# First part of a fused S4 and feed-forward kernel: kernel folds moved from VectorE to ScalarE and GpSimd, row-edge stages kept in PSUM for the first group, and other instruction orders

## The diff under test

- The folds of the taps into `em1` and `em3`: ScalarE writes every scaled term (24 in place of 12), the second and third into spare room in `xr` and `xo`, and GpSimd adds them up; VectorE's `further_terms` are gone.
- For edge group 0, `edge_ve1`, `edge_ve2` and `edge_ve3` write their product in place in PSUM, and read it from there; `edge_double_first` on ScalarE reads PSUM too. The other groups keep the SBUF tile `et`.
- The sums and vectors of the state (`state_sum`, `state_vectors`) stand ahead of the wait for the styles; their last part is `state_halves`, behind `resolvents`.
- `blurs(1)` is cut in two, and the copy out of K stands between its halves; `scaled3(2)` and `transposed` stand ahead of it. `edge_ve3` stands ahead of `layer0(1)`, `edge_ve0` ahead of `through(0, 1)`.
- TensorE: `edge_pe1` ahead of `resolved`, `twisted` between the halves of `pair(0, 1)`, `second_transform`, `edge_pe2` and `edge_pe3` ahead of `layer0(1)`; in turn 1, `flipped` ahead of `pair(1, 0)`, and on ScalarE `toeplitz` ahead of `pair_sums`.
- Loads: `vecs` is issued before `mod_w`, and `w1` and `em2` before `roots`.

```diff
...
@@ -320,13 +321,14 @@
-def edge_double_first(nc, act, sh):
+def edge_double_first(nc, act, sh, bank):
...
             o = shift + odd
-            ins = nc.scalar.activation(sh.de[half, :, :, o:o + 7:2], sh.et[src, :, :, 0:4], ACT.Copy)
+            ins = nc.scalar.activation(sh.de[half, :, :, o:o + 7:2],
+                                       bank[src, 0:EB * 8].rearrange("p (b s n) -> p b s n", s=2, n=4), ACT.Copy)
     ins.then_inc(sh.edge_up, 1)
@@ -334,10 +336,13 @@
     et = sh.et[:, :, :, 0:4]
-    edge_link(ve, sh, V.tensor_tensor(et, bank[:, 0:EB * 8].rearrange("p (b s n) -> p b s n", s=2, n=4),
-                                      edge_tab(sh, e, T_S2, 4), ALU.mult), (e, 1))
+    prod = bank[:, 0:EB * 8].rearrange("p (b s n) -> p b s n", s=2, n=4)
+    corner = view(flat4(sh.et), 0, (12, EB), (9, 2))
+    if e == 0:
+        et, corner = prod, view(bank, 0, (8, EB), (7, 2))
+    edge_link(ve, sh, V.tensor_tensor(et, prod, edge_tab(sh, e, T_S2, 4), ALU.mult), (e, 1))
     edge_link(ve, sh, V.tensor_tensor(et, et, edge_tab(sh, e, T_B2, 4), ALU.add))
-    corner = view(flat4(sh.et), 0, (12, EB), (9, 2))
     g = EB * (e % 2)
@@ -354,10 +359,11 @@
     ve.wait_ge(sh.pe_edge, 4 * e + 3)
-    edge_link(ve, sh, V.tensor_tensor(sh.et[LOW, :, :, :], bank[LOW, 0:EB * 12].rearrange("p (b s n) -> p b s n", s=2, n=6),
-                                      edge_tab(sh, e, T_S3, 6, LOW), ALU.mult), (e, 2))
+    prod = bank[LOW, 0:EB * 12].rearrange("p (b s n) -> p b s n", s=2, n=6)
+    et = sh.et[LOW, :, :, :] if e else prod
+    edge_link(ve, sh, V.tensor_tensor(et, prod, edge_tab(sh, e, T_S3, 6, LOW), ALU.mult), (e, 2))
     for half, odd in ((LOW, 0), (HIGH, 1)):
-        ins = V.tensor_tensor(view(flat4(sh.ee), 1, (8, EB), (3, 2), (1, 3), rows=half), sh.et[LOW, :, :, odd:6:2],
+        ins = V.tensor_tensor(view(flat4(sh.ee), 1, (8, EB), (3, 2), (1, 3), rows=half), et[:, :, :, odd:6:2],
                               edge_tab(sh, e, T_B3, 3, LOW), ALU.add)
...
@@ -598,15 +605,26 @@
+    def fold(buf, sums):
+        slots, tasks = iter(range(8)), []
+        for to, half, terms in sums:
+            spare = [buf[half, P * n:P * n + P].rearrange("p (c o) -> p c o", c=2) for n in itertools.islice(slots, len(terms) - 1)]
+            tasks.append((to, [(w, f, at_) for (w, f), at_ in zip(terms, [to] + spare)]))
+        return tasks
     def fold1():
-        return [(sh.em1[hs, :, q, HALF[p]],
-                 [(w1[hs, :, k, :], UP[2 * o + 1 - p + k]) for k in range(KW) if 0 <= 2 * o + 1 - p + k < 4])
-                for hs, q, o in ((LOW, 0, 0), (HIGH, 0, -1), (LOW, 1, 1)) for p in range(2)]
+        return fold(xr[:, :, :].rearrange("p q n -> p (q n)"),
+                    [(sh.em1[hs, :, q, HALF[p]], hs,
+                      [(w1[hs, :, k, :], UP[2 * o + 1 - p + k]) for k in range(KW) if 0 <= 2 * o + 1 - p + k < 4])
+                     for hs, q, o in ((LOW, 0, 0), (HIGH, 0, -1), (LOW, 1, 1)) for p in range(2)])
     def fold3():
-        return [(sh.em3[HALF[i % 2], :, i // 2, :],
-                 [(w3T[HALF[i % 2], :, k, :], DOWN[i - k]) for k in range(KW) if 0 <= i - k < 4]) for i in range(6)]
+        return fold(xo[:, :],
+                    [(sh.em3[HALF[i % 2], :, i // 2, :], HALF[i % 2],
+                      [(w3T[HALF[i % 2], :, k, :], DOWN[i - k]) for k in range(KW) if 0 <= i - k < 4]) for i in range(6)])
@@ -626,8 +644,8 @@
                 sp.dma_start(styT[:, :], d["style"]).then_inc(style_in, 16)
+                sp.dma_start(vec[:, :, :, :].rearrange("p a b c -> p (a b c)"), d["vecs"]).then_inc(style_in, 16)
                 sp.dma_start(mwT[:, 0, :, :].rearrange("p a b -> p (a b)"), d["mod_w"][:, 0:NL * P]).then_inc(style_in, 16)
-                sp.dma_start(vec[:, :, :, :].rearrange("p a b c -> p (a b c)"), d["vecs"]).then_inc(style_in, 16)
                 sp.dma_start(w3T[:, :, :, :].rearrange("p a b c -> p (a b c)"), d["w3"]).then_inc(w3_in, 16)
@@ -790,8 +808,23 @@
             tap_sums(0)
+            pool.wait_ge(root_ready, 1)
             pool.wait_ge(mats_hi, 2)
             G.tensor_tensor(m0_l[:, :, :, :], m0f[:, :, :, :], m0_h[:, :, :, :].bitcast(F32), ALU.subtract).then_inc(mats_lo, 1)
+            def folded(n, tasks):
+                pool.wait_ge(em_first, n)
+                pool.wait_ge(in_lo, 1)
+                for r in range(1, KW):
+                    for to, terms in tasks:
+                        if r < len(terms):
+                            ins = G.tensor_tensor(to, to, terms[r][2], ALU.add)
+                    if r < KW - 1:
+                        pool_link(pool, sh, ins)
+                ins.then_inc(folds, 1)
+                pool.wait_ge(folds, n)
@@ -845,6 +878,8 @@
                 if turn_is(i, -1):
+                    folded(1, fold1())
+                    folded(2, fold3())
@@ -871,9 +906,9 @@
                 act.dma_start(ssm[:, :], d["ssm"]).then_inc(ssm_in, 16)
-                act.dma_start(roots[:, :, :].rearrange("p a b -> p (a b)"), d["c_roots"]).then_inc(roots_in, 16)
                 act.dma_start(w1[:, :, :, :].rearrange("p a b c -> p (a b c)"), d["w1"]).then_inc(fold_in, 16)
                 act.dma_start(sh.em2[:, :, :, :].rearrange("p a b c -> p (a b c)"), d["em2"]).then_inc(fold_in, 16)
+                act.dma_start(roots[:, :, :].rearrange("p a b -> p (a b)"), d["c_roots"]).then_inc(roots_in, 16)
                 act.dma_start(roles[:, :], d["c_roles"]).then_inc(roles_in, 16)
@@ -888,9 +923,10 @@
-            def first_terms(tasks):
+            def terms_of(tasks):
                 for to, terms in tasks:
-                    ins = A(to, terms[0][0], ACT.Copy, scale=terms[0][1])
+                    for w, f, place_ in terms:
+                        ins = A(place_, w, ACT.Copy, scale=f)
                 ins.then_inc(em_first, 1)
@@ -923,9 +959,9 @@
             act.wait_ge(sh.edge_pads, 1)
-            first_terms(fold1())
+            terms_of(fold1())
             act.wait_ge(w3_in, 16)
-            first_terms(fold3())
+            terms_of(fold3())
...
@@ -1064,12 +1100,12 @@
                     odd_times(i - 1)
+                if turn_is(i, 1):
+                    toeplitz()
                 if first(i):
...
                     pair_evacuated(i, 0)
-                if turn_is(i, 1):
-                    toeplitz()
                 if here(i + 2):
@@ -1190,16 +1226,6 @@
-            def further_terms(tasks):
-                for r in range(1, KW):
-                    for to, terms in tasks:
-                        if r < len(terms):
-                            w, f = terms[r]
-                            last = V.scalar_tensor_tensor(out=to, in0=w, scalar=f, in1=to, op0=ALU.mult, op1=ALU.add)
-                    if r < KW - 1:
-                        link(last)
-                last.then_inc(folds, 1)
             x, n_, rr, pp = stp[:, 0:1], stp[:, 1:2], stp[:, 2:3], stp[:, 3:4]
@@ -1223,6 +1249,8 @@
                 link(V.tensor_copy(vb[:, 1, :], va[:, 0, :]))
+            def state_halves():
@@ -1357,14 +1385,24 @@
             def blurs(g):
-                src = ps_step[:, 0:7 * C].rearrange("p (k c) -> p k c", c=C)
+                blurs_begin(g)
+                blurs_end(g)
+            def blurs_begin(g):
                 ve.wait_ge(step2_done, at(g))
...
                     ve.wait_ge(vm_in[1], 32 * g)
+                taps(g, 0, 4)
+            def blurs_end(g):
+                taps(g, 4, NBLUR)
+            def taps(g, n0, n1):
+                src = ps_step[:, 0:7 * C].rearrange("p (k c) -> p k c", c=C)
                 todo = ((0, 0, 6), (6, 2, 6), (2, 0, 6), (1, 1, 5), (4, 0, 6), (3, 1, 5), (6, 0, 0), (5, 1, 5))
-                for n, (j, k0, k1) in enumerate(todo):
+                for n, (j, k0, k1) in list(enumerate(todo))[n0:n1]:
                     to = vv[:, (k0 + j) // 2:(k1 + j) // 2 + 1, :]
@@ -1471,11 +1509,13 @@
                 step_reduced()
+                state_sum(0)
+                state_sum(1)
+                state_vectors()
                 ve.wait_ge(style_in, 48)
...
                 variances(0)
-                state_sum(0)
                 inverse(0)
@@ -1488,33 +1528,29 @@
                 through(0, 0)
-                state_sum(1)
-                state_vectors()
                 blurs(0)
                 scaled3(1)
+                edge_ve0(nc, ve, sh, 0, ps_p)
                 through(0, 1)
-                edge_ve0(nc, ve, sh, 0, ps_p)
                 resolvents()
+                state_halves()
                 composed1(1)
                 resolvents_scaled()
-                ve.wait_ge(em_first, 1)
-                further_terms(fold1())
                 layer0(0)
+                composed2(0)
                 through(0, 2)
-                composed2(0)
                 transfer()
...
                 twiddles()
-                blurs(1)
                 scaled3(2)
                 transposed()
-                ve.wait_ge(em_first, 2)
```

(50 more changed lines are left out.)

## The computation

```python
def _L0_cond_ref(x, style, weights, biases, mod_w, mod_b):
    ...
    s = style @ mw.T + mb
    weight = SCALE * w * s[:, None, :, None]
    demod = lax.rsqrt(jnp.sum(weight * weight, axis=(2, 3)) + EPS)
    weight = weight * demod[:, :, None, None]
    ...
    if typ == 'same':
        out = jax.vmap(_conv_same)(x, weight) + b[None, :, None]
    elif typ == 'upsample':
        out = jax.vmap(_conv_up)(x, weight.transpose(0, 2, 1, 3)) + b[None, :, None]
        out = _blur(out, 2.0 * blur_k, (1, 1))
    elif typ == 'downsample':
        xb = _blur(x, blur_k, (2, 2))
        out = jax.vmap(_conv_down)(xb, weight) + b[None, :, None]
...
def _L0_attn_ref(u, Lambda_ri, p_ri, q_ri, Vc_ri, Ct_ri, Bp, D, log_step):
    B = (Vc @ Bp.astype(Vc.dtype)).reshape(-1)
    step = jnp.exp(log_step)[0]
    K = _s4_kernel(Lambda, p, q, B, Ct, step, L).astype(u.dtype)
    y = jnp.fft.irfft(jnp.fft.rfft(u, n=n) * jnp.fft.rfft(K, n=n), n=n)[..., :L]
    return y + D[0] * u
...
x = x + _L0_attn_ref(_L0_cond_ref(x, ...), ...)
x = x + _L0_ffn_ref(_L0_cond2_ref(x, ...), ...)
```

## Baseline

| | |
|---|---|
| median of 3 runs | 1405.72 us (1403.64 to 1406.2) |
| profiled execution | 1407.42 us, span 1405.6 us, mean granted clock 0.988 |
| busy, whole span | PE 96%, DVE 68%, ACT 58%, POOL 56% |

### One profiled run, no edit

How to read it: one execution, slowest core, us unless ns; L and a number is a source line. 1 busy time by engine, 2 the same in 40 slices (tenths; PEclk the granted TensorE clock), 3 DMA queues, 4 the chain that set the end, 5 groups by cost and what they waited for, 6 DMA issues and landing times.

```text
span 1405.6 us, 23389 instructions
## 1 busy us (share of the span) xinstructions
PE 1350.5 (96%) x8559; PEld 1277.0 (91%) x8559; DVE 959.5 (68%) x2145; ACT 819.8 (58%) x1637; POOL 789.3 (56%) x586
## 2 busy tenths in 40 slices
PE   4679999989999999999999999999999999999998
PEld 3568889989999998899999999999999999999998
DVE  7977887897777788876555765556556555565543
ACT  3377677777888877775454544545445454544530
POOL 4257666666667766665455454554545555454542
PEclk9699999999999999999999999999999999999999
DMA  3234344545544564453352423424243342424322
GB/s 126 69 88 121 100 133 133 149 112 143 141 131 126 143 156 130 121 150 91 112 112 81 136 77 102 118 74 137 84 120 100 98 122 74 142 79 120 101 81 83
DMA packets 85988, 158.64 MB, mean 113 GB/s; under 512 B 26473, under 2 KB 47858, under 8 KB 85746
## 3 DMA queue, kind: packets, MB, share of 16 engines
q1 hardware_dynamic: 84610, 155.18, 39.8%
q10 hardware_dynamic: 1264, 1.96, 0.4%
HBM read 94.18 MB, written 33.56 MB: 91 GB/s over the span
## 4 chain that ended last, share of the span: by engine, by line
PE 83%; DVE 10%; ACT 3%; POOL 2%; issue 1%; DMA 1%; SPq 0%; DVEq 0%; POOLq 0%; ACTq 0%
PE psum L1589 26%; PE psum L1591 26%; PE psum L1590 25%; PE psum L1697 3%; DVE vv L1373 1%; ACT u_h L1021 1%; DVE a_l L1385 1%; ACT xin L965 1%; DVE a_f L1390 0%; ACT xs_h L970 0%; DMA vec<-in_vecs_dram 0%; DVE vm_l L1379 0%; DVE em L1198 0%; DVE de L350 0%; PE psum L1860 0%
## 5 line engine op out<-in xcount | busy, mean ns | idle before, releaser
L800 POOL TENSOR_TENSOR vbuf<-vbuf 128x512 f32<-128x512 f32 x64 | 97.5, 1523 | 297.7 <-ACT vbuf L1016 297.5
L1589 PE MATMUL psum<-wt_h,u_h 128*128 128x386 f32 (+1 forms) x760 | 260.9, 343 | 0.0
L1591 PE MATMUL psum<-wt_h,u_l 128*128 128x386 f32 (+1 forms) x760 | 258.1, 340 | 0.0
L1590 PE MATMUL psum<-wt_l,u_h 128*128 128x386 f32 (+1 forms) x760 | 257.6, 339 | 0.0
L814 POOL TENSOR_TENSOR vm_f<-vm_f 128x512 f32<-128x512 f32 x64 | 82.9, 1296 | 170.6 <-DVE vm_l L1379 170.6
L1385 DVE SCALAR_TENSOR_TENSOR a_l<-psum,tabs,a_h 128x512 fp32r<-128x512 f32 x128 | 94.9, 749 | 119.5 <-ACT a_h L984 119.0
L1589 PE MATMUL psum<-a_h,vm_h 128*128 128x256 f32 x512 | 154.5, 302 | 4.6 <-ACT vbuf L1009 3.1
L1009 ACT ACTIVATE vbuf<-psum,tabs 128x512 f32<-128x512 f32 x128 | 105.3, 822 | 85.7 <-PE psum L1591 85.7
L825 POOL TENSOR_TENSOR xs_l<-xin,xs_h 128x1024 fp32r<-128x1024 f32 x64 | 141.6, 2213 | 21.3 <-ACT xs_h L970 21.3
L1021 ACT ACTIVATE u_h<-psum 128x1024 fp32r<-128x1024 f32 x64 | 65.6, 1025 | 146.9 <-PE psum L1697 146.8
L1590 PE MATMUL psum<-a_l,vm_h 128*128 128x256 f32 x512 | 146.6, 286 | 0.0
(11 more groups left out here) (297 smaller groups left out, 4057.6 us busy)
## 6 DMA issues: line engine op xcount, KB each, us to landing
vm_f<-vv SPq DMA_DIRECT2D x256, 112.0 KB, 2.5
xin<-in_x_ph_dram SPq DMA_DIRECT2D x32, 512.0 KB, 4.5
xr<-in_x_row_dram SPq DMA_DIRECT2D x32, 512.0 KB, 4.9
x1d<-xr SPq DMA_DIRECT2D x64, 256.0 KB, 3.3
xin<-x1d SPq DMA_DIRECT2D x32, 512.0 KB, 5.2
xr<-x1d SPq DMA_DIRECT2D x64, 256.0 KB, 5.7
xo<-in_b_base_dram SPq DMA_DIRECT2D x32, 512.0 KB, 3.9
out_dram<-xo SPq DMA_DIRECT2D x31, 512.0 KB, 3.0
```

The source lines that it names most:

```text
L800: G.tensor_tensor(v3[:, :, 1:H:2], v3[:, :, 1:H:2], by_odd, ALU.subtract).then_inc(v3_odd, 1)
L1589: nc.tensor.matmul(to, stat_h, mov_h, start=first_ and n == 0, stop=False, skip_group_check=True)
L1590: nc.tensor.matmul(to, stat_h, mov_l, start=False, stop=False, skip_group_check=True)
L1591: ins = nc.tensor.matmul(to, stat_l, mov_h, start=False, stop=end, skip_group_check=True)
```

## Forecast, written ahead of the run

TensorE bounds the whole run, but VectorE holds the first 93 us. Folds -5.1, stalls given back +1.5, state sums -2.2, edge stages and K -1.5, copies +2: -5.3 us, to 1400.5 us (range 1397.5 to 1404.3).

## Timing with the edit

The edit hardly moved the run time (-0.2%).

| | before | changed |
|---|---|---|
| median of 12 runs | 1405.34 us (1403.64 to 1407.12) | 1403.32 us (1399.1 to 1405.14) |
| profiled execution | 1407.42 us, span 1405.6 us | 1403.37 us, span 1401.6 us |
| mean granted clock of the profiled execution | 0.988 | 0.988 |

The ratio of the runs is 0.998, with a 95% interval of 0.9971 to 0.9989: the changed kernel is 1.5 to 4.1 us faster, 2.8 us in the middle (2.0 us by the medians). Its twelve runs do not lie evenly: four took 1399.1 to 1400.8 us, at a mean granted clock of 0.991 to 0.993, and eight took 1402.7 to 1405.1 us, at 0.988 to 0.990.

What follows compares the result with a forecast made beforehand.

Steps and rivals of the forecast that it cites:

- VectorE holds the chain of waits in the first 93 us: Start of the kernel: VectorE, busy almost without a gap from 10 to 76 us, delays TensorE; shortening its list moves everything behind.
- The folds: VectorE at 43 and 64 us: removing 3.28 and 1.81 us saves 5.1 us, less 1.5 us given back for stalls.
- the copies' term: ScalarE before the first weight rounding: twelve copies at 0.31 us take 3.7 us against 1.55 us of room, adding about 2 us.
- The state sums into VectorE's idle time, 2.2 us: VectorE: state sums and vectors, 28.96 to 31.42 us, move into idle time before the styles, saving about 2.2 us.
- Stalls of the edge stages and an earlier K, 1.5 us: Start: edge stages read PSUM instead of stalling on SBUF, K leaves earlier so Toeplitz rows are not last; together about 1.5 us.
- the two landmarks: TensorE: first transpose (77.07 us before) some 4 us earlier, first state-space product (93.32 us before) some 6 us earlier.
- The sum itself: Whole change, terms added: -5.1 + 1.5 - 2.2 - 1.5 + 2 = -5.3 us.
- Later turns are full, so I carry it to the end one for one: Turns behind the start: being full, they pass the start's whole gain to the end of the run.

## Afterwards

### Why the prediction was right, and where it was wrong

The prediction put the kernel at 1400.5 us, 5.3 us faster, within 1397.5 to 1404.3 us. It became 1403.32 us, 2.8 us faster (1.5 to 4.1 us). The direction and the range held; the gain came out at about half by the ratio of the runs, and at 2.0 us by the medians. The range was set without the two later losses told below (1.9 and 0.8 us in the traces); that it still covered them is in part luck.

**The main cause of the outcome.** The work up to the first state-space product became about 4.5 us shorter, and some 2 us of that were lost in turn 2, where TensorE waits for GpSimd and then runs at half speed, and 0.8 us more near 171 us, behind a second such stretch. Shown: in the two traces TensorE's lead is 5.8 us at the first state-space product, 5.5 us behind the wait of 2.09 us for `vs_l`, and 4.0 us fifteen matmuls later, with the granted clock at 0.50 from 101.0 to 104.4 us; at 173 us it is 3.2 us. With GpSimd's `squares(1)` and `tap_sums(1)` taken away from ahead of that wait in both kernels, the change is worth 4.8 us by the ratios (1401.08 to 1397.06 us by the medians), and the lead in the traces stays whole: 3.5 us at the first state-space product, 3.5 us behind turn 2, 4.0 us near the end. With the waits left and TensorE kept busy in them, the changed kernel took 1398.74 us in place of 1403.32 us (2.8 us less by the ratios, as the medians fall in different groups of unevenly spread runs), while the same filler left the kernel before where it was (1405.13 us, ratio 1.0).

**"VectorE holds the chain of waits in the first 93 us": right.** With the folds alone put back on VectorE the first state-space product came 2.9 us later (90.45 us against 87.54 us), with the state sums alone put back 2.7 us later (90.23 us). Each is one trace against one; three traces with the changed order of the start lie between 87.16 and 88.02 us.

**The folds: mechanism right, the copies' term mis-sized.** The prediction took 5.1 us off VectorE's list, gave 1.5 us back for stalls beside GpSimd and charged 2 us for ScalarE's extra copies, 1.6 us net. The net was 2.9 us. The copies cost 0.9 us, not 2, so the part on VectorE was about 2.9 + 0.9 = 3.8 us, an estimate from these two, near the 3.6 us forecast (5.1 less 1.5). On the copies: the weight rounding moved from 20.78 to 21.71 us, since the 24 copies took 5.7 us (15.97 to 21.71 us) where the twelve of before took 3.3 us (16.71 to 20.03 us), and ScalarE had 1.55 us of room. The prediction added twelve times 0.31 us, which is the busy time of one copy and not its pitch of 0.24 us, from one start to the next. GpSimd's twelve additions (7.1 us, from 27.70 to 34.84 us) fell on little: VectorE then works mostly on PSUM, and the blurs took 2.31 us for six, as before.

**The state sums into VectorE's idle time, 2.2 us: size about right, the reason only half.** The kernel with them back was 2.7 us slower to the first state-space product. But the idle time ahead of the styles depends on when the first loads land. In the trace of before the first style product started at 7.78 us and VectorE read it at 9.89 us; in two further traces of the same program up to there it started at 5.70 and 5.52 us and was read at 7.82 and 7.63 us. With the state work ahead of the styles VectorE read it at 9.45, 9.76, 9.73 and 9.41 us in four traces, though the product had started at 6.73, 6.06, 6.26 and 5.36 us: 2.7, 3.7, 3.5 and 4.1 us later, in place of 2.1 us. So the move costs 0.6 to 1.9 us at the front, most where the loads come early, which the prediction left out, and gives back more at the blurs (29.29 us against 32.24 us with the state work back).

**Stalls of the edge stages and an earlier K, 1.5 us: the instructions became shorter, what that brought is not shown.** The two pairs of edge instructions that took 2.43 and 2.32 us with SBUF as their input take 0.71 and 0.57 us with PSUM. It is not SBUF alone that was slow. With the edge stages still on SBUF the first pair took 0.72 us in a trace in which GpSimd was idle beside it (the kernel before with TensorE kept busy in its waits; first line below). And with PSUM as input it took 0.71 us although GpSimd worked beside its second half (the changed kernel with the folds put back on VectorE; the two lines behind).

```profile
68.49 0.72 DVE L360 TENSOR_TENSOR ee<-et,tabs 64x192 f32<-64x192 f32 x2
```

```profile
63.89 0.71 DVE L366 TENSOR_TENSOR ee<-psum,tabs 64x192 f32<-64x192 f32 x2
64.17 1.49 POOL L833 TENSOR_TENSOR vbuf<-vbuf 128x512 f32<-128x512 f32 x1 [13.14 <-ACT vbuf L1050]
```

The Trainium skill, in "GPSIMD Engine Reference", section 8 "Key points", says that GpSimd shares its SBUF interfaces with VectorE and contends with VectorE instructions that have two SBUF inputs or run in a two-port mode. For the first pair, which reads two SBUF tiles in the kernel before and one in the changed kernel, the traces agree; for the second (2.32 us beside GpSimd from SBUF, 0.57 us beside GpSimd from PSUM) they show the effect but not the mode. The wait of 2.06 us for the Toeplitz rows is gone as well. These were not undone one by one. The folds and the state sums, put back one at a time, already account for 2.9 + 2.7 = 5.6 us of the pair's 5.8 us, so unless parts overlap little is left for this term.

**The forecast of the two landmarks, 4 and 6 us earlier: near for the pair of traces that were compared, the second too high as a typical value.** The first transpose and the first state-space product came 5.0 and 5.8 us earlier. The sum itself said 5.3 us, and the prediction does not say what takes the rest of its 6. But the profiled run of before took 1407.42 us against a median of 1405.34 us, and its first loads landed late. Three traces of the program of before put the first state-space product at 93.32, 92.36 and 90.61 us, three of the changed one at 88.02, 87.54 and 87.16 us: means of 92.1 and 87.6 us, 4.5 us apart. The loads are not all of it: the trace that reached it at 92.36 us had them at 5.52 us, earlier than the one with 90.61 us. The base of the sum was a run, not the kernel.

**"Later turns are full, so I carry it to the end one for one": the step that failed.** Turn 2 is not full. GpSimd's list there (`vm_f`, `as_l`, `xs_l`, then `squares(1)`, then `vs_l`) holds TensorE up, and the wait grew from 1.7 to 2.1 us (0.4 us of the lead). Then the clock: in the eight profiles of this study every wait of 2.1 or 2.4 us for `vs_l` (seven of them, in four kernels) was followed by a half-speed stretch of 3.4 us, the single one of 1.7 us was not, and none lay behind these places in the four kernels where the waits were removed or filled. What a stretch cost depends on what follows it. In turn 2 it was 1.5 us. Behind turn 5 both kernels have one, and without it (the filled kernels) TensorE waits 1.1 us for VectorE ten microseconds later: so it cost the kernel before 0.1 us, but the changed kernel, which waits there even behind its slow stretch, 0.8 us. That is the second piece of lead lost, 4.0 to 3.2 us near 171 us; with the filler in both kernels it is not lost (4.05 us ahead of turn 5, 3.9 us at 200 us). The Trainium skill, in "TensorE: Matmul & The Clock Gate", section "HAM oscillation — how this bites in real kernels", says that a wait between groups of matmuls can leave the next group cold, and that the penalty is half of the slow time. For turn 2 the trace agrees nearly: 1.5 us for a stretch of 3.4 us, where half would be 1.7 us. Behind turn 5 it does not hold of the whole time, 0.1 and 0.8 us, as later waits take the rest.

What stays open: why four of the twelve runs of the changed kernel took 1399.1 to 1400.8 us, at a clock of 0.991 to 0.993. That they escape the two stretches is not shown, as no trace shows such a run, and it would not be enough: without its two stretches of 3.4 us the profiled run would have had 0.990 in place of 0.988 (an estimate). The clock of the start varies too: the first slow stretch of the start lasted 10.2 us in one of three traces with the changed order and 13.7 us in the other two, and the filled kernel still has runs at 1398.6 to 1398.7 us (0.993 to 0.994) and at 1401.3 to 1401.4 us (0.990 to 0.991). Open too is why the lead grows again from 3.1 to 4.0 us between 190 and 1390 us.

### What to carry to other kernels

A lead won at the start is kept only if no engine's list further on has a lump of its own; before carrying it to the end, look for the first wait of the limiting engine behind the change, and ask what the lead does to the length of that wait and to the clock behind it. An idle slot ahead of a load is a property of one run: look at a second trace, or take only the part of it that the load leaves in all of them. Preparation for a later phase belongs where its engine waits anyway, not right ahead of what the limiting engine needs: moved by some turns, 7.1 us of it were worth 3.4 us in the kernel before and 0.38%, 5.3 us, in the changed one. The new place was not free either: in both traces 1.6 us were lost again in waits near 150 us.

### What the runs showed of the hardware that was not expected

In all three kernels where TensorE had waited 2.1 us in turn 2, its granted clock fell to 0.50 for 3.4 us behind the wait; in the one trace where it had waited 1.7 us there, the clock stayed at 1.00. Filling the waits with matmuls that nothing reads made the kernel faster, 1398.74 against 1403.32 us by the medians and 2.8 us by the ratios. A pair of VectorE instructions on two SBUF tiles took 2.43 us with GpSimd at work beside it and 0.72 us with GpSimd idle; with one of the inputs in PSUM it took 0.71 us, with GpSimd idle and with GpSimd at work beside its second half. The same program reached the same instruction 2.7 us apart in two runs (93.32 and 90.61 us), and about 2 us of that stood already at the first product on loaded data (7.78 and 5.70 us).
